# Attention scores on top of a bias that TensorE writes into PSUM, in a fused window attention and graph kernel

## The edit

TensorE first writes the bias and mask into the four banks, with the identity as the stationary operand, and the score matmuls accumulate on them. VectorE takes the maximum and does the subtraction straight from PSUM, each in two parts of 128x1024. The banks are free again after the subtraction and no longer after the addition. A table `bias_now` holds the bias of the present kind of strip, and VectorE rewrites it when the kind changes (the last strip of an image has another mask).

```diff
+        def set_bias(d, kind):
+            e = d.eng
+            by_half = bias[:, :].rearrange("p k (a b) s -> p k a (b s)", a=2)
+            d.step(e.tensor_copy(bias_now[:, :, 0:3], by_half[:, kind].unsqueeze(2).broadcast_to([P, 2, 3, 2 * L])))
+            d.step(e.tensor_copy(bias_now[:, :, 3], by_half[:, kind + 1]))
+        def kind_of(t):
+            return 2 * ((t - 1) % 16 // 15)
...
-                e.tensor_tensor(taken[:, :, 0:n], sums[:, :, 0:n],
-                                biases[:, :, kind:kind + 1].broadcast_to([P, 2, n, 2 * L]),
-                                ALU.add).then_inc(biased, 1)
-                if g:
-                    e.tensor_tensor(taken[:, :, n:8], sums[:, :, n:8], biases[:, :, kind + 1:kind + 2],
-                                    ALU.add).then_inc(biased, 1)
-                e.wait_ge(biased, t * 3 + 1 + 2 * g + OPEN)
-                own.step(e.tensor_reduce(row_max[:, g], prob[g][:, :, :, :], AX, ALU.max))
+                sums = bank[:, 0:4, :].rearrange("p (a b) (w c s) -> p a (b w) c s", a=2, w=4, c=2)
+                for a in range(2):
+                    own.step(e.tensor_reduce(row_max[:, g, :, 2 * a:2 * a + 2], sums[:, a], AX, ALU.max))
+                if g and kind_of(t + 1) != kind_of(t):
+                    set_bias(own, kind_of(t + 1))
                 own.settle()
-                e.tensor_tensor(pr, pr, row_max[:, g].rearrange("p w h -> p (w h)").unsqueeze(2)
-                                .broadcast_to([P, 32, L]), ALU.subtract).then_inc(centered, 1)
+                for a in range(2):
+                    top = row_max[:, g, :, 2 * a:2 * a + 2].unsqueeze(3).broadcast_to([P, 8, 2, L])
+                    last = e.tensor_tensor(prob[g][:, :, 2 * a:2 * a + 2, :], sums[:, a], top, ALU.subtract)
+                    if a:
+                        last.then_inc(centered, 1)
...
-                e.wait_ge(biased, t * 3 + g + OPEN)
+                e.wait_ge(centered, t * 2 + g + OPEN)
+                for half in range(2):
+                    for b in range(2):
+                        spread = bias_now[:, half] if g and b else bias_now[:, half, 0:1].broadcast_to([P, 4, 2 * L])
+                        e.matmul(bank[:, 2 * half + b, :], con("ident"), spread, start=True, stop=False)
                 for w in range(8):
                     for half in range(2):
                         rws = slice(64 * half, 64 * half + 64)
                         m = e.matmul(bank[:, 2 * half + w // 4, P * (w % 4):P * (w % 4) + P],
                                      q2[rws, 8 * g + w].rearrange("c v t -> c (v t)"),
-                                     k2[rws, 8 * g + w].rearrange("c k s -> c (k s)"), start=True, stop=True)
+                                     k2[rws, 8 * g + w].rearrange("c k s -> c (k s)"), start=False,
+                                     stop=w % 4 == 3)
                 m.then_inc(s_full, 1)
```

More of the change, by code:

```diff
@@ L225, in program @@
         s_full = sem("s_full")
-        biased = sem("biased")
         centered = sem("centered")
@@ L302, in program @@
         bias = sb("bias", [P, 4, NH // 2, L])
+        bias_now = sb("bias_now", [P, 2, 4, 2 * L])
         wq_s = sb("wq_s", [C, C])
@@ L450, in dve_bias @@
                                            mask[rws, kind:kind + 1, :].broadcast_to([64, NH // 2, L]), ALU.add))
+            d.settle()
+            set_bias(d, 0)
             d.settle()
@@ L643, in scores @@
                 if not has_n:
-                    pass_over(e, biased, t * 3 + g, 1 + g)
                     pass_over(e, centered, t * 2 + g, 1)
@@ L649, in scores @@
                 e.wait_ge(pt_full[1], t * 4 + 2 * g + 2 + OPEN)
[L650 to L655, removed]
-                e.tensor_tensor(taken[:, :, 0:n], sums[:, :, 0:n],
-                                biases[:, :, kind:kind + 1].broadcast_to([P, 2, n, 2 * L]),
-                                ALU.add).then_inc(biased, 1)
-                if g:
-                    e.tensor_tensor(taken[:, :, n:8], sums[:, :, n:8], biases[:, :, kind + 1:kind + 2],
-                                    ALU.add).then_inc(biased, 1)
-                e.wait_ge(biased, t * 3 + 1 + 2 * g + OPEN)
-                own.step(e.tensor_reduce(row_max[:, g], prob[g][:, :, :, :], AX, ALU.max))
-                own.settle()
-                pr = prob[g][:, :, :, :].rearrange("p w h s -> p (w h) s")
-                e.tensor_tensor(pr, pr, row_max[:, g].rearrange("p w h -> p (w h)").unsqueeze(2)
-                                .broadcast_to([P, 32, L]), ALU.subtract).then_inc(centered, 1)
+                sums = bank[:, 0:4, :].rearrange("p (a b) (w c s) -> p a (b w) c s", a=2, w=4, c=2)
[3 more added lines that the diff above has]
+                    set_bias(own, kind_of(t + 1))
+                own.settle()
+                for a in range(2):
[3 more added lines that the diff above has]
+                        last.then_inc(centered, 1)
             def normalize(g, u):
@@ L1609, in _ @@
         def _(e):
-            for t in (biased, centered, chunk_step, diff_ready, edge_used, idx_ready, *y_evac, fin_ready, turn_asked, node_done):
+            for t in (centered, chunk_step, diff_ready, edge_used, idx_ready, *y_evac, fin_ready, turn_asked, node_done):
                 e.sem_inc(t, OPEN)
```

## The computation

```python
attn = jnp.einsum('bhct,bhcs->bhts', q, k) * DK ** (-0.5)
bias = bias_table[_REL_IDX].reshape(L, L, NH).transpose(2, 0, 1)   # L = 64 tokens of a window, NH = 8 heads
attn = attn + bias[None]
attn = attn.reshape(B, NW, NH, L, L) + _ATTN_MASK[None, :, None]   # 0 or -100, by the window's place
attn = jax.nn.softmax(attn, axis=-1).reshape(B * NW, NH, L, L)
out = jnp.einsum('bhts,bhcs->bhct', attn, v)
```

## Where the time went without the edit

| | us |
|---|---|
| median of 3 runs | 7841.29 (7838.96 to 7842.05) |
| profiled execution, its time | 7837.09 |
| its span in the profile | 7835.2 |
| first indirect loads of the second part | after about 1858 |
| VectorE, TensorE, GpSimd busy over the span | 3370.9, 2597.1, 4719.1 |
| mean granted TensorE clock | 0.662 |

### One profiled run, no edit

The page is one execution under the profiler, slowest core; times in us unless marked ns, Lnnn a source line. Parts: engine busy times, 40 slices in busy tenths (PEclk is TensorE's granted clock), DMA queues, the critical chain, the costliest instruction groups (busy, mean ns, idle before and its releaser), DMA issues.

```text
span 7835.2 us, 55256 instructions
## 1 busy us (share of the span) xinstructions
PE 2597.1 (33%) x17554; PEld 1640.5 (21%) x17554; DVE 3370.9 (43%) x4232; ACT 2131.0 (27%) x3636; POOL 4719.1 (60%) x4876
## 2 busy tenths in 40 slices
PE   5777887774121221212122221212122121210012
PEld 3445554442111111111111111111111111110011
DVE  8997788887332423234232333222121211111267
ACT  2556555552111111111111111111111111110168
POOL 1111111114777777777777777777777777777674
PEclk8889989986565665656566565656656565655555
DMA  1111011001122222222222222221111111111168
GB/s 57 35 33 35 29 32 35 29 30 53 42 76 54 58 72 58 72 54 74 56 71 59 58 72 54 76 54 38 37 35 38 32 41 31 42 29 22 43 222 280
DMA packets 282176, 454.88 MB, mean 58 GB/s; under 512 B 120509, under 2 KB 201629, under 8 KB 259741
## 3 DMA queue, kind: packets, MB, share of 16 engines
q1 hardware_dynamic: 134358, 395.59, 13.9%
q0 software_dynamic: 147648, 56.99, 7.3%
HBM read 231.34 MB, written 220.90 MB: 58 GB/s over the span
## 4 chain that ended last, share of the span: by engine, by line
POOL 54%; issue 18%; DMA 2%; DVE 1%; ACT 1%; SPq 0%; POOLq 0%; PE 0%; ACTq 0%; DVEq 0%
POOL gath L1332 53%; DMA yo<-y_dram 1%; ACT yo L1593 1%; POOL got L1603 1%; DVE yo L1553 0%; DVE fin L1543 0%; DMA out<-fin 0%; SPq L1897 0%; DVE sc L1483 0%; DVE s L1481 0%; DVE sc L1495 0%; DVE sc L1487 0%; DVE sc L1493 0%; DVE s L1489 0%; DVE s L1497 0%
## 5 line engine op out<-in xcount | busy, mean ns | idle before, releaser
L1332 POOL DMA_INDIRECT gath<-node_rows,idx x4352 | 4181.4, 961 | 1326.2 <-issue 1326.2
L1295 PE MATMUL bank<-xm,w_s 128*128 128x512 f32 x1024 | 628.9, 764 | 3810.2 <-ACT scratch_i L1313 3796.3
L1251 DVE TENSOR_TENSOR adst_in<-bank,gath 128x256 f32<-128x256 f32 x68 | 53.4, 786 | 2946.0 <-DMA gath<-node_rows,idx 2946.0
L1316 ACT ACTIVATE bank<-diff 128x256 f32<-128x256 f32 x68 | 26.3, 387 | 4004.1 <-DVE diff L1268 4004.1
L1295 PEld LDWEIGHTS bank<-xm,w_s 128*128 128x128 f32 x1024 | 224.0, 242 | 4169.3 <-ACT scratch_i L1313 4051.1
L1079 POOL TENSOR_TENSOR scratch_i<-xc,dst_f 128x480 f32<-128x480 f32 x64 | 98.4, 1538 | 1132.2 <-ACT dst_f L996 1132.2
L1303 PE MATMUL bank<-w_s,scratch_i 128*128 128x128 f32 x4096 | 520.7, 291 | 202.2 <-DVE scratch_i L1238 147.4
L1238 DVE TENSOR_TENSOR scratch_i<-bank,b_s 128x512 f32<-128x512 f32 x256 | 175.2, 691 | 940.3 <-PE bank L1303 936.0
L1303 PEld LDWEIGHTS bank<-w_s,scratch_i 128*128 128x128 f32 x4096 | 505.0, 206 | 258.7 <-DVE scratch_i L1238 151.3
L1313 ACT ACTIVATE scratch_i<-bank,b_s 128x512 f32<-128x512 f32 x512 | 345.0, 686 | 258.2 <-PE bank L1295 257.4
L1090 POOL TENSOR_TENSOR x<-xc,dst_f 128x512 f32<-128x512 f32 x64 | 131.0, 2067 | 387.8 <-ACT dst_f L996 387.8
(11 more groups left out here) (215 smaller groups left out, 5339.2 us busy)
## 6 DMA issues: line engine op xcount, KB each, us to landing
gath<-node_rows,idx POOLq DMA_INDIRECT x4352
y_dram<-scratch_i SPq DMA_DIRECT2D x64, 1024.0 KB, 3.9
yo<-y_dram SPq DMA_DIRECT2D x64, 1024.0 KB, 7.2
edge_rows<-rows SPq DMA_DIRECT2D x68, 768.0 KB, 3.3
line<-moved SPq DMA_DIRECT2D x21, 2048.0 KB, 6.3
moved<-line SPq DMA_DIRECT2D x20, 2048.0 KB
scratch_i<-in_x SPq DMA_DIRECT2D x64, 256.0 KB, 2.8
x_dram<-x SPq DMA_DIRECT2D x64, 256.0 KB, 2.2
```

Source lines behind the costliest of these rows:

```text
L1295: e.matmul(bank[:, k % 2, :], w1_s[:, k // 2, P * (k % 2):P * (k % 2) + P], xm[par][:, :], start=True, stop=True).then_inc(up_full, 1)
L1332: e.indirect_dma_start(gath[par][:, j, :], None, node_rows, bass.IndirectOffsetOnAxis(ap=idx[par][:, j:j + 1].bitcast(U32), axis=0)).then_ ...
```

## A guess before measuring

VectorE was taken to bind the early and plain rounds, TensorE those turning the keys back. Terms of -27, +20 and -14 us gave -21 us: 7820 us, between 7775 and 7870; faster 0.48, within 0.2% 0.25, slower 0.27.

## Measured

The kernel now needs 0.89% more time.

The kernel takes 7910.89 us after the change (median of 4 runs, 7906.71 to 7915.92) against 7841.67 us for the kernel before, timed beside it: slower, ratio 1.0089 (95% interval 1.0076 to 1.0101), or +69 us.

A forecast was written before the change was run, and what follows sets the result against it.

The forecast's parts named there:

- What is off the rounds does not matter: First 1,850 us, 34 attention rounds beside the sorting network: gathers start after both, so a round's change reaches the end in full.
- VectorE's lost pass: Each half round: VectorE loses one pass over 2,048 columns, same cost from PSUM or SBUF; about 2.3 us, 4.6 per round.
- TensorE's added work: Just ahead of the scores: four 128x512 identity matmuls per half, taken as 1.98 us, so 4.0 us per round.
- How the sum was split over the rounds: Ten early rounds -2.7 us each, -27 us; eight that turn back, +20 us; sixteen others about -0.9 each, -14 us.
- Who binds the rounds: VectorE binds early rounds (98.13 of 100 us busy) and the round of 47.94 us (46.70 busy).
- "TensorE binds" the rounds that turn the keys back: Eight rounds, TensorE busy 45.53 of 53.36 us: +4.0 us less about 1.5 of shrinking waits for VectorE, +20 us together.
- VectorE's waits ahead of the node copies would grow: In the rounds, VectorE's 160.3 us of waiting for TensorE before the node copies was to grow; no size given.
- The way to the other side: TensorE's 4.0 us exposed in all 16 rounds with a turn and most others: +64 us less some 25, 7880 us.

## Afterwards

### Why the prediction was wrong

The main cause of the +69 us: the identity matmuls keep TensorE busy for about 3.6 us per half round, 7.2 us per round, and most of that lengthens the rounds. Put alone into the kernel before, they cost 176 us; VectorE's side alone (the kernel after without these matmuls) gained 96 us. A round is one pass of the loop over the image's strips, with two halves of scores. In late rounds TensorE also transposes sorting keys (across in one round, back in the next), and a third, plain round follows without; early rounds have none of this.

The prediction said that only the rounds matter, that VectorE would lose one pass of 2.3 us per half, that TensorE would gain four matmuls of 128x512 worth 1.98 us per half, and that the balance would be -21 us: 7820 us, range 7775 to 7870. Step by step:

- **What is off the rounds does not matter: right.** The rounds end 73.2 us later, and the profiled span grew by 77.0 us (7835.2 to 7912.2).
- **VectorE's lost pass: right in size.** Two passes from PSUM take 2.36 and 2.35 us against 2.29 from SBUF, so next to nothing is paid for reading PSUM, and VectorE's busy time in the rounds fell by 136.6 us, 4.3 us per round where 4.6 was forecast. Without the new matmuls 96 us of it reached the end.
- **TensorE's added work: this step failed.** It was set at 1.98 us per half and is about 3.6 us. The row it was read from said x4 and 1.98 us, and the four were taken for four matmuls of the program. They were four instructions: a float32 matmul of this shape appears as two. The program's own code would have told it, since the line of that row issues one matmul for each of two halves of a strip. The same shows in the scores, where 16 matmuls in the code are x32 in the timeline. With half of the matmuls left out, the rest took 1.8 us per half, about what the prediction had assumed for all four. The kernel then took 7818.9 us, near the predicted 7820.
- **How the sum was split over the rounds: only partly right, even at the size assumed.** With half of the matmuls, 8 early rounds changed by -0.6 us each, where -2.7 was forecast. The rounds that turn the keys back changed by +0.2 us, where +2.5 was forecast, and the others by -0.6 to -0.7, where -0.9 was. The total agreed partly because the first two misses cancel.
- **Who binds the rounds: right for the plain round before, and not carried on.** VectorE bound the plain round at 46.70 of 47.94 us busy. The prediction kept it there. TensorE was already busy for 37.53 us of that round and idle for 10.41. It got 7.55 us more work, but its idle time fell only to 6.78 us. VectorE's idle time went from 1.24 to 9.47 us, 7.5 of them ahead of its two maxima, where it waits for the scores.
- **"TensorE binds" the rounds that turn the keys back: only in part.** VectorE was busy for just 31.92 of 53.36 us there, and yet its lost pass alone shortened these rounds by 2.2 us, where the prediction credited 1.5. Adding half of the matmuls to that kernel then cost 2.4 of their 3.6 us. The scores pass from TensorE to VectorE and the banks pass back, so work of either engine counts there.
- **VectorE's waits ahead of the node copies would grow: right, but this is not where the loss shows.** They grew from 179.1 to 191.3 us over the rounds. The wait for the scores grew from 26.8 to 205.3.
- **The way to the other side was named, but short.** It put the kernel at 7880 us if TensorE's added time were exposed in all rounds with a turn and most of the others. Its +64 us is only sixteen rounds of 4.0 us, so the others are not in it, and the 4.0 is the same mis-sized term. It stayed 31 us below the measured time.

The change in length of a round against the kernel before, by kind of round. A round is taken from one start of VectorE's first `ot` (its normalized attention output) to the next (mean us of one; 30 of the intervals):

```
                      early(8)  across(8)  back(7)  plain(7)
kernel after            +1.1      +2.9      +3.2      +3.0
matmuls alone           +5.0      +6.5      +5.5      +6.0
without the matmuls     -3.1      -3.1      -2.2      -2.7
half of the matmuls     -0.6      -0.6      +0.2      -0.7
```

The loss lies in every kind of round, and not just in those that turn the keys back, where the prediction put one.

With VectorE's side the same in four kernels, time goes with the length of the matmuls. The wait is VectorE's, ahead of its maximum, from 100 us to the first indirect load:

| identity matmuls per half | TensorE us per half | VectorE's wait, us | against the kernel before, us |
|---|---|---|---|
| none | 0 | 21.8 | -96 |
| four in bf16 | 0.96 | 65.6 | -66 |
| two in float32 | 1.81 | 112.8 | -18 |
| four in float32 (the change) | 3.63 | 205.3 | +69 |

Over 64 halves the last row is 232 us of TensorE's time, of which 165 reach the end. The first 0.96 us cost the least: 30 of 61 us.

Two rivals are out. If reading PSUM twice or freeing the banks later were the cause, the kernel without the identity matmuls would have kept the loss, but it was 96 us faster than before. If accumulating on a bias had a fixed cost, bf16 matmuls of the same count in the same place would have kept it, but they took 0.96 us per half instead of about 3.6 and gave a kernel 66 us faster than before. Place plays a part through TensorE's idle time: the same float32 matmuls moved into TensorE's waits took 7819.6 us, 91 below the change as made (85 if each is taken against the kernel before of its own series). TensorE's idle time fell by 70.2 us, and its busy time by 20.4. How the last 20 us divide between the clock and the overlap of neighbouring matmuls was not separated.

On the length of these matmuls, the Trainium skill's page "FP8 and Floating Point Precision", section "TensorE Precision Notes", says that true FP32 needs four passes through the array. The runs agree: 3.63 us in float32 against 0.96 in bf16 for the same four matmuls, a ratio of 3.8.

### What to carry to other kernels

Before moving work to another engine, cost it by the program's own calls: find a line of the same shape and dtype, count the calls in the code, and divide the timeline's time by that, not by the count of instructions in the row. Do it for each kind of operation: in this trace the float32 matmuls come as two instructions and the float32 transposes as one. Then redo the balance of the stage with the new busy times of both engines: here 4.3 us per round came off an engine that was nearly full and about 7.2 us went onto one that was busy for 78% of the plain round and whose waits closed only in part. Two engines that hand the same banks to each other are not two separate budgets. If such matmuls are wanted, a shorter dtype or a place in TensorE's own waits decides the sign: -66 us in bf16, with the bias rounded, and -16 us when moved, against +69 us as made.

### What the runs showed of the hardware

- A float32 matmul of 128x512 is two instructions in the trace and takes about 0.9 us in a row of four (3.63 us); in bf16 it is one and takes 0.24 us (four in 0.96 us). A float32 transpose of 128x128 is one: 16 calls per half in the code, 1024 instructions for 64 halves in the trace. The 32 attention calls per half that follow them (`bank<-pt,vb`) are 64, or 4096 in all.
- VectorE's subtraction over 128x1024 from PSUM took 1219 ns in the mean, and single sorting steps of the same shape from SBUF take 1.22 us: no price for the source (the means of the sorting steps over the rounds are higher, 1273 to 1315 ns). The Trainium skill's page "VectorE: DVE Perf Modes", section "The TRN2 errata", gives a larger fixed term for PSUM than for SBUF (120 against 58 cycles); the measurement of these operations does not show that difference.
- The granted clock of TensorE in the rounds rose from 0.88 before to 0.93 after (means from 100 us to the first indirect load); 0.90 of it was reached without the new matmuls. The new matmuls are busy for 236.4 us there in the records, yet TensorE's busy time rose by only 189.6 us, so about 47 us went elsewhere: 17 of them also with VectorE's side alone, the rest to a higher clock or to overlap with neighbours, which the records don't separate. The plain round of the kernel before has a stretch at the lower of the two levels, 1.2 GHz: eight transposes from 1039.19 us took 1.97 us at a granted clock of 0.50, behind an idle time of 3.81 us. Eight from 1003.67 us, behind working matmuls, took 1.04 us at 1.00.
